# Cross-attention and feed-forward over eight batches: one batch's output and feed-forward and the next one's projections in pieces between attention visits

### What is the reference?

```python
# x (8, 512, 256), ctx (8, 1024, 256), 16 heads of 16 channels, hidden size 1024, all float32
x = x + xattn(layernorm(x), ctx, mask)      # mask (8, 512, 1024) is all zeros in this draw
x = x + ffn(layernorm(x))

# xattn: q = h Wq^T + bq; k = ctx Wk^T + bk; v = ctx Wv^T + bv
#        softmax(q k^T / 4 + mask) v, then Wo^T + bo
# ffn:   gelu(h bin(w1)^T + b1) bin(w2)^T + b2,  bin(w) = mean|w| per row * sign(w)
```

### What does the change do?

TensorE, ScalarE, VectorE and the DMA queue all get one `iteration(n, p)`: attention of batch n, in visits of three scores, a piece, three scores and then the values that are due, where the pieces are the output projection of batch p = n - 1 and the value, key and query projections of batch n + 1 (the last three value pieces are of batch n itself). The feed-forward of p stands in one block between scores 37 and 40. Accumulators and pieces share two PSUM banks of their own; probability buffers become eight; the mask comes in four parts; stack copies of a head group wait for that group's last scores; GpSimd issues no DMAs any more, SyncE issues them all. The last batch's output and feed-forward run behind the last iteration, as before.

```diff
-        probs = sb("probs", [P, 4, T])
+        probs = sb("probs", [P, 8, T])
-        acc = [es.enter_context(nc.psum_tensor(f"acc{i}", [P, S], F32)) for i in range(2)]
-        bank = [slot[2][:, a * S:(a + 1) * S] for a in range(2)]
+        bank = [es.enter_context(nc.psum_tensor(f"bank{i}", [P, S], F32))[:] for i in range(2)]
 # TensorE
-                for j in range(1, NG * KC):
-                    scores(n, 2 * j)
-                    scores(n, 2 * j + 1)
-                    values(n, j - 1)
-                stage_b(n, False)
-                stage_a(n + 1, used)
-                stage_o(n, used[2] + 1)
-                project_v(range(KC - 1), used)
-                transpose_y(n)
-                project_v(range(KC - 1, KC), used)
-                stage_f(n, used_before_f(n), True)
+            def iteration(n, p, first, last):
...
+                for e in range(22, 25):
+                    scores(n, e)
+                pe.wait_ge(acc_taken, NG * n + 1)
+                if not first:
+                    for c in range(CT):
+                        project_o(1, c, bank[0])
+                for e in range(25, 28):
+                    scores(n, e)
+                for j in range(9, 12):
+                    values(n, j)
...
+                if not first:
+                    pe.wait_ge(xn2_ready, p + 1)
+                    pe.wait_ge(exp_done, SLOTS * n + 36)
+                    for c in range(CT):
+                        transpose_y(c, half_slot(2, c))
+                pe.wait_ge(acc_taken, NG * n + 2)
+                if not last:
+                    project_q(0, bank[1])
+                    pe.wait_ge(exp_done, SLOTS * n + 37)
+                    project_q(1, half_slot(0, 0))
...
+                    up(p, 0)
+                    up(p, 1)
+                    k_piece()
...
+                    up(p, 2)
+                    up(p, 3)
+                    for m in range(4):
+                        down(p, m)
+                        up(p, m + 4)
+                    down(p, 4)
+                    down(p, 5)
+                    pe.wait_ge(gelu_done, HC * p + 6)
+                    scores(n, 38)
+                    pe.wait_ge(gelu_done, HC * p + 8)
+                    scores(n, 39)
+                    down(p, 6)
+                    down(p, 7)
+                if not last:
+                    pe.wait_ge(k_lo, 4 * n + 5)
+                    project_k(1, bank[1])
+                if not first:
+                    pe.wait_ge(f_taken, p + 1)
+                for e in range(40, 43):
+                    scores(n, e)
+                for j in range(17, 20):
+                    values(n, j)
...
+            iteration(0, None, True, False)
+            pe.wait_ge(signs_ready, 1)
+            with pe.Fori(0, NB - 2) as i:
+                iteration(i + 1, i, False, False)
+            n = NB - 1
+            iteration(n, n - 1, False, True)
 # ScalarE
+                    exps(n, 0, 38)
+                    split_y(p)
...
+                    nc.scalar.activation(act_idle, zero[:], ACT.Gelu)
+                    gelu(p, 0)
+                    gelu(p, 1)
...
+                    for m in range(2, HC):
+                        gelu(p, m)
+                    nc.scalar.activation(act_idle, zero[:], ACT.Exp)
+                exps(n, 38, 40)
```

More of the change, by code:

```diff
@@ L44 @@
 SUM_LO, SUM_HI = 2.0 ** -30, 2.0 ** 30
[L47 to L56, removed]
-STACK = 16 * 16
+SLOTS = 2 * NG * KC
+GS = 2 * KC
+STEPS = NG * (KC - 1)
+STACK = 16 * 16
+V_PIECES = ((0,), (1, 2), (3, 4), (5, 6), (7,))
+NV = len(V_PIECES)
+V_AFTER = (22, 24, 26, 28)
+X_SCORES = NH * ST
+MP = S // P
 def layer(nc, x, ctx_t, mask, wq_t, wk_t, wv_t, wo_t, bq, bk, bv_row, bo_row, w1, w1_t, w2_t, b1, b2_row,
@@ L208, in _, with iteration @@
-            build_stacks((0, 0, 0))
-            with sp.Fori(0, NB - 1) as n:
-                build_stacks(used_after_b(n))
+            stack(2)
+            stack(3)
+            def iteration(n, p, first, last, load_next_x):
+                if not last:
+                    sp.wait_ge(v_ready, NV * n + NV)
+                    load_ctx(n + 1)
+                if not first:
+                    sp.wait_ge(mask_used, MP * n)
+                load_mask(n, 0, stage[:])
+                if load_next_x:
+                    sp.wait_ge(tx_ready, CT * n + 2 * CT)
+                    load_x(n + 2, xn, x_loaded)
+                sp.wait_ge(mask_used, MP * n + 1)
+                load_mask(n, 1, stage[:])
+                if first:
+                    sp.wait_ge(alpha_ready, 2)
+                else:
+                    sp.wait_ge(out_ready, 2 * p + 2)
+                    store(p)
+                load_x(n, y, res_loaded)
+                sp.wait_ge(mask_used, MP * n + 2)
+                load_mask(n, 2, stage[:])
+                if not last:
+                    sp.wait_ge(k_lo, 4 * n + 8)
+                    sp.wait_ge(q_lo, 2 * n + 4)
+                    sp.wait_ge(slot_ready, SLOTS * n + GS)
+                    stack(0)
+                sp.wait_ge(mask_used, MP * n + 3)
+                load_mask(n, 3, stage[:])
+                if not last:
+                    for g in range(1, NG):
+                        sp.wait_ge(slot_ready, SLOTS * n + GS * (g + 1))
+                        stack(g)
@@ L211, in _ @@
+            iteration(0, None, True, False, True)
+            with sp.Fori(0, NB - 3) as i:
+                iteration(i + 1, i, False, False, True)
+            iteration(NB - 2, NB - 3, False, False, False)
+            iteration(NB - 1, NB - 2, False, True, False)
             for a in range(2):
@@ L218, in _ @@
                 with sp.Fori(0, NB) as i:
-                    build_stacks(used_exact(i))
+                    b = i + NB
+                    sp.wait_ge(xn2_free, 16 * i + 16 * NB)
+                    load_x(i, xn, x_loaded)
+                    load_ctx(i)
+                    load_x(i, y, res_loaded)
+                    for part in range(MP):
+                        load_mask(i, part, probs[:, 2 + part, :])
+                    sp.wait_ge(k_lo, 4 * b + 4)
+                    sp.wait_ge(q_lo, 2 * b + 2)
+                    for g in range(NG):
+                        stack(g)
+                    sp.wait_ge(out_ready, 2 * b + 2)
+                    store(i)
+                sp.wait_ge(xn2_free, 16 * 2 * NB)
         @block.gpsimd
@@ L290, in _ @@
+                with pool.Fori(0, 2 * NB) as k:
+                    power(k + 2 * NB + 1)
         @block.tensor
         def _(pe):
-            def transpose_x(n, used):
-                pe.wait_ge(xn_ready, n + 1)
-                if used is not None:
-                    pe.wait_ge(slot_free[1], used[1])
-                for c in range(CT):
-                    for m in range(ST):
-                        last = nc.tensor.transpose(slot[1][:, c * S + m * P:c * S + (m + 1) * P],
-                                                   xn[:, m, c * P:(c + 1) * P], ident[:])
-                last.then_inc(slot_ready, 1)
@@ L302, in project_k @@
-            def project_k(t, to, first=False):
-                for half in range(2):
-                    if first:
-                        pe.wait_ge(ctx0_loaded[half], 16)
-                    for c in range(CT):
-                        last = nc.tensor.matmul(slot[to][:, half * S:(half + 1) * S], wk[:, c, t * P:(t + 1) * P],
-                                                ctx_s[:, c, half * S:(half + 1) * S],
-                                                start=(c == 0), stop=(c == CT - 1))
-                last.then_inc(slot_ready, 1)
@@ new lines, in project_v, with project_o @@
+            def project_v(i, to):
+                for kk, kc in enumerate(V_PIECES[i]):
+                    for c in range(CT):
+                        last = nc.tensor.matmul(to[:, kk * D:(kk + 1) * D], ctx_s[:, c, kc * P:(kc + 1) * P],
+                                                wv[:, c, :], start=(c == 0), stop=(c == CT - 1))
+                last.then_inc(v_ready, 1)
+            def project_o(a, c, to):
+                for m in range(2):
+                    last = nc.tensor.matmul(to[:, m * D:(m + 1) * D],
+                                            attnT[:, c, (2 * a + m) * P:(2 * a + m + 1) * P], wo[:, c, :],
+                                            start=(c == 0 and m == 0), stop=(c == CT - 1 and m == 1),
+                                            skip_group_check=True)
+                if c == CT - 1:
+                    last.then_inc(o_ready, 1)
@@ new lines, in transpose_y, with mean_w2 @@
+            def transpose_y(c, to):
+                for m in range(ST):
+                    last = nc.tensor.transpose(to[:, m * P:(m + 1) * P], xn2[:, m, c * P:(c + 1) * P], ident[:])
+                last.then_inc(ty_ready, 1)
+            def mean_w2(half, to):
+                for m in range(HC):
```

(244 more changed lines are left out.)

917 lines of the change are left out of this document (443 added, 474 removed).

### What did one profiled run look like?

One profiled execution on the slowest core, in us unless ns is written; L12 is line 12 of the kernel. 1 busy time (PEld: TensorE's weight loads), 2 busy tenths in 40 slices (PEclk: granted clock), 3 DMA queues, 4 the chain that ended last, 5 costly groups with the idle time before them and its releaser, 6 DMA issues.

```text
span 842.1 us, 13446 instructions
## 1 busy us (share of the span) xinstructions
PE 768.9 (91%) x4578; PEld 358.5 (43%) x4578; DVE 461.6 (55%) x840; ACT 583.1 (69%) x643; POOL 57.9 (7%) x96
## 2 busy tenths in 40 slices
PE   4687999999999999999999999999999999999755
PEld 2522248322672237522582226622384226822244
DVE  3703557436870667518672477716674277717364
ACT  1277943999169963799359983799538992699621
POOL 0010000200001000010002000010001100010000
PEclk9878999999999999999999999999999999999958
DMA  8699209971399407991099704993089812993000
GB/s 279 108 181 167 64 1 131 158 185 50 47 134 175 167 0 98 142 234 50 10 140 158 208 8 66 134 184 140 0 117 159 198 50 32 135 171 113 0 1 28
DMA packets 29749, 93.03 MB, mean 110 GB/s; under 512 B 9760, under 2 KB 11296, under 8 KB 25376
## 3 DMA queue, kind: packets, MB, share of 16 engines
q1 hardware_dynamic: 20304, 57.12, 44.2%
q0 software_dynamic: 9424, 35.65, 15.1%
HBM read 38.21 MB, written 4.19 MB: 50 GB/s over the span
## 4 chain that ended last, share of the span: by engine, by line
PE 38%; ACT 30%; issue 20%; SPq 4%; DMA 3%; DVE 3%; ACTq 1%; POOL 0%; DVEq 0%
ACT probs L557 29%; PE slot L455 8%; PE acc L468 7%; PE slot L307 7%; PE slot L336 5%; PE slot L316 3%; PE slot L428 3%; DMA k_stack<-k_split 2%; PE acc L368 2%; SPq L203 2%; SPq L205 2%; PE slot L353 1%; PE slot L298 1%; DMA ctx_s<-in_ctx_t 1%; DVE xl L762 1%
## 5 line engine op out<-in xcount | busy, mean ns | idle before, releaser
L557 ACT ACTIVATE probs<-slot 128x1024 f32<-128x1024 f32 x512 | 472.9, 1127 | 27.0 <-PE slot L353 26.9
L368 PE MATMUL acc<-probs,v_aug 128*32 128x512 f32 x2048 | 276.2, 612 | 26.3 <-ACT probs L557 1.4
L353 PE MATMUL slot<-q_stack,k_stack 64*128 64x512 f32 x1024 | 192.1, 451 | 12.9 <-DMA k_stack<-k_split 12.7
L353 PEld LDWEIGHTS slot<-q_stack,k_stack 64*128 64x128 f32 x1024 | 78.2, 187 | 221.5 <-issue 202.9
L368 PEld LDWEIGHTS acc<-probs,v_aug 128*32 128x32 f32 x2048 | 40.6, 108 | 136.2 <-ACT probs L557 126.0
L691 DVE TENSOR_TENSOR y<-y,bo_s 128x1024 f32<-128x1024 f32 x8 | 9.8, 1226 | 137.2 <-DMA y<-in_x 137.2
L574 ACT ACTIVATE hf<-slot,b_s,alpha 128x512 f32<-128x512 f32 x64 | 49.9, 779 | 45.9 <-DVE hl L774 39.4
L307 PE MATMUL slot<-ctx_s,wk 128*128 128x512 f32 x128 | 60.6, 617 | 9.5 <-DMA ctx_s<-in_ctx_t 9.5
L685 DVE TENSOR_SCALAR_CACHE_REDUCE stage<-stage 128x2048 f32<-128x2048 f32 x16 | 36.5, 2283 | 52.8 <-DMA stage<-in_mask 52.8
L569 ACT CAST xh<-slot 128x512 fp32r<-128x512 f32 x16 | 8.7, 588 | 81.5 <-PE slot L441 81.5
L468 PE MATMUL acc<-w_sign,hh 128*128 128x256 f32 x256 | 64.7, 287 | 0.4 <-DVE hl L774 0.4
(11 more groups left out here) (87 smaller groups left out, 607.6 us busy)
## 6 DMA issues: line engine op xcount, KB each, us to landing
k_stack<-k_split SPq DMA_DIRECT2D x256, 128.0 KB, 6.8
q_stack<-q_split SPq DMA_DIRECT2D x256, 64.0 KB, 6.6
stage<-in_mask POOLq DMA_DIRECT2D x16, 1024.0 KB, 12.4
ctx_s<-in_ctx_t POOLq DMA_DIRECT2D x7, 1024.0 KB, 15.1
y<-in_x POOLq DMA_DIRECT2D x8, 512.0 KB, 9.7
xn<-in_x POOLq DMA_DIRECT2D x7, 512.0 KB, 13.3
out<-xn POOLq DMA_DIRECT2D x7, 512.0 KB, 9.7
ctx_s<-in_ctx_t SPq DMA_DIRECT2D x2, 512.0 KB, 7.8
```

The costliest lines, as they stand in the source:

```text
L353: last = nc.tensor.matmul(slot[e % 3][:, a * S:(a + 1) * S], k_stack[ROWS * a:ROWS * (a + 1), p, kc * P:(kc + 1) * P], q_stack[ROWS * a:RO ...
L368: last = nc.tensor.matmul(acc[g % 2][32 * h:32 * h + 32, :], v_aug[:, kc, g % 2, (g // 2) * GH + h, :], probs[:, e % 4, (h % 2) * S:(h % 2 ...
L557: nc.scalar.activation(probs[:, e % 4, :], slot[e % 3][:], ACT.Exp, scale=SCALE).then_inc(slot_free[e % 3], 1)
```

### What were the times without the change?

| | |
|---|---|
| time, median of 3 runs (range) | 840.65 us (839.1 to 842.17) |
| profiled execution, its own time | 843.69 us |
| its span in the trace | 842.1 us |
| mean granted TensorE clock | 0.972 of full speed |
| TensorE busy, matmuls | 768.9 us (91%) |
| ScalarE busy | 583.1 us (69%) |
| VectorE busy | 461.6 us (55%) |
| GpSimd busy | 57.9 us (7%) |
| exponentials (L557), 512 of 128x1024 | 472.9 us busy, mean 1127 ns of one |
| values matmuls (L368), 2048 | 276.2 us busy |
| scores matmuls (L353), 1024 | 192.1 us busy |

### Did it help?

New time over old: 1.0323, so slower.

The changed kernel takes 867.21 us (862.29 to 871.78, four runs), against 841.41 us before beside it: ratio 1.0323, 95% interval 1.0266 to 1.038. It is slower by 3.2%, where 765 us and faster was forecast. Lines of the profiled execution's page follow: busy time, then the busy tenths of TensorE and ScalarE and the granted clock in 40 slices of the span.

A forecast was written before the change was run, and what follows sets the result against it. ScalarE was taken to bound attention and TensorE the rest, handing over instead of overlapping. Attention 64 plus feed-forward 22 us gives 86 against 97.3 a batch; 841 - 77 = 764, predicted 765 us, between 728 and 810.

The forecast's parts named there:

- 77 us come from overlap.: Whole batch: TensorE projections moved between attention visits cut 97.3 us to 86, 11 us at each of seven boundaries.
- the room on TensorE: Attention: grouping six scores, then three values, with eight probability buffers makes room for moved TensorE work.
- 1.45 us a step, 32 steps 47 us: Attention: estimated TensorE time for grouped scores and values; with 16 us of moved work it makes 63.
- The moved pieces: Between attention visits: some 15 us of projections and the 1 us transpose of x, 16 us together.
- The feed-forward block: The one block outside attention visits, with queries and a key piece: about 22 us a batch.
- ScalarE is busy for all of the attention stretch.: Attention before the change: ScalarE busy for all of 55.00 us, 61 exponentials at 0.90 us each.
- The strongest way to the other side: VectorE's round trips, 115 us, 880 us.: Between pieces: 1.5 us lost in some 11 visits of 7 batches, 115 us back, near 880 us; slower given 0.07.
- Start and tail hardly change.: Kernel start and last batch's tail: hardly any change, so only the seven boundaries' 77 us come off.

### Why was the prediction wrong?

**What made the kernel slower.** The main cause is a loop through the DMA transfers that SyncE issues, a term that the prediction put at nothing: it didn't look at the DMAs at all. In each iteration 64 stack copies start when the last keys are split, and behind them come the next context and the first mask part. The DMA engines are full for 57.1 us until that mask has landed. VectorE counts the mask ahead of the copy to xnT (the transposed next input), which TensorE waits for; then the feed-forward block and the key pieces follow, and the last key split starts the copies again. One turn, from first stack copy to first stack copy, went from 305.53 to 406.29, 100.8 us, against 97.3 us a batch before. With the values' matmuls cut, TensorE was busy for 7.5 us less an iteration, and yet an iteration stayed at 101.2 us, while TensorE's waits for the first stack copies and for the xnT copy more than doubled (2.1 to 5.6 and 3.0 to 6.3 us an iteration): the loop, not the work, set the pace. With the mask issued ahead of the context the kernel took 841.2 us, with the first head group's query copies issued early 826.4, with both 817.8, 2.6% faster than before. So 49 of the 867 us hang on where a few DMAs stand in the order. Moving VectorE's count alone behind the copy was not run.

**"77 us come from overlap."** The forecast was that TensorE's projections fit between attention visits and so shorten a batch from 97.3 to 86 us. That overlap came about, and its size was wrong: with the mask and the query copies moved, the kernel gains 22 us over the kernel before, not 77. The term that failed is the room on TensorE, "1.45 us a step, 32 steps 47 us". With both DMA moves, scores and values of a batch take 23.0 + 29.9 us from start to start, 52.9, or 1.65 us a step; before it was 58.6. A step's values take 0.93 us of it and its two slots of scores 0.72: grouping saved about 0.2 us a step, not 0.4. The moved pieces came to 18 us (values' projection 7.9, output 3.8, three key quarters 5.2, transposes 1.3) where the prediction had 16; it had read 28 of 32 matmuls as the whole of the values' projection. The feed-forward block was sized well: 21.7 against 22. Together that is 92.9 us, and with some short waits 93.4 in the mean, instead of 86: 44 us over the six whole iterations. The first and the last iteration together took 170.8 us where the sum implies 154 (165.4 before, less 11), another 17 whose reason was not followed, and the start gave 6.5 back. That is the way from 764 to 817.8.

The prediction saw that TensorE was busy for 51.77 of 55 us in attention and counted on room all the same. The Trainium skill, "Trainium Kernel Development and Optimization", section "Performance Expectations", calls matmul busy time a bad metric for how close a kernel is to roofline, because matmuls are pipelined. For the question here, how much work still fits beside the rest, it came near: 93.83 us busy in a batch before, and 92.9 us an iteration when little else held it. Some of that is luck, since in between attention's matmuls fell by 5.7 us and the others rose by 1.3.

**"ScalarE is busy for all of the attention stretch."** Right as far as the runs go: with TensorE's work in that stretch cut, the kernel before gained nothing (858.4 us in one run, the granted clock fell to 0.81 there), and ScalarE still took 0.92 us for each exponential. But TensorE stood right behind it, with 3.5 us idle in 97.3, so work could not be put beside the exponentials for nothing.

**"The strongest way to the other side: VectorE's round trips, 115 us, 880 us."** Near in the number, 867 us, by luck and not by the mechanism. VectorE did hold TensorE up, but mainly at one place in an iteration, not at 11 visits, and because it waited for a DMA itself: making that DMA land earlier took 26 us off.

**"Start and tail hardly change."** Nearly right: in the changed kernel the first exponential starts at 37.3 instead of 43.8 us, and the tail behind the last one stays at 50 us (49 before).

### What carries over to other kernels?

Software pipelining hides work only in an engine's idle time: add up each engine's start-to-start time over a whole batch first, and if one engine already fills 94 of 97 us, expect little: here 93.4 us an iteration was the best with all the work in it. When a load is issued behind many copies, write down the loop that runs through them (last producer, copies, loads behind them, the consumer that gates the next producer), time it to the landing of the load and not to its issue, and compare its length with the batch. A wait that grows when the waiting engine's work is cut points to the end of such a loop, and not to a delay to be added up.

### What did the runs show of the hardware?

Small copies can fill the DMA engines at a modest rate. In the changed kernel the 64 stack copies of 64 and 128 KB left one every 0.64 us, and landed one every 0.79 (308.93 to 358.80), so that the time from issue to landing grew from 4.0 to 11.8 us for the key copies. The DMA share, the last number but one, was 1.01 at 147 GB/s; when context and mask came in behind them (360 to 363), the engines moved 379 GB/s at a share of 1.03.

```profile
305.50:347.40 41.90, 39.08 (x254) 17.84 (x254) 21.68 (x48) 33.96 (x37) 1.01 (x1) 1.00 1.01 147
```

The granted clock fell behind some of TensorE's waits. In the changed kernel this is its wait for VectorE's copy, which ended at 364.66, and the 3.4 us behind it (windows: length; busy PE, PEld, DVE, ACT, POOL; clock; DMA share; GB/s):

```profile
360.80:364.60 3.80, 0.07 (x4) 0.00 (x0) 1.83 (x4) 1.26 (x2) 0.00 (x0) 0.97 0.63 223
364.60:368.00 3.40, 3.34 (x16) 1.68 (x17) 0.60 (x2) 0.32 (x1) 0.00 (x0) 0.53 0.46 154
368.00:374.00 6.00, 6.00 (x20) 3.44 (x19) 2.79 (x4) 3.81 (x7) 0.00 (x0) 1.00 0.00 0
```

The clock is near its lower level (1.2 of 2.4 GHz) for 3.4 us, and the eight transposes at 366.53 take 1.51 us to the next start, where the kernel with both DMA moves takes 0.93. I estimate the cost of such a stretch at 3.4 x (1 - 0.53) = 1.6 us, so a wait costs more than its length.

Less work on TensorE came with a lower clock too: with most of the values' columns cut in the kernel before, TensorE had no wait over 0.5 us between its third batch and its last, and yet the clock of the attention stretch was 0.81 and that of the whole span 0.864, and the kernel took 17 us more. An experiment that leaves out TensorE's work must therefore be read with the granted clock beside it.
